# The last two query and key projections of the next image, moved from the head loop to the place before FF1

## The chip, the cores and the metric

One core of a Trainium2 chip runs the whole program. The metric is the device time of one execution, in microseconds (us). Three runs of the kernel before gave 2740.16, 2742.26 and 2742.55; their median is 2742.26.

## The reference

Eight images of 256 x 256 pass three stages. The first turns each into 256 tokens of width 256 by a wavelet gate and adds a class token, so a sequence has S = 257 tokens. The second is a tower of four attention layers (L = 4), the third a layer of routed experts. The change touches the second alone. One of its layers is, cut to what matters:

```python
qkv = h @ W_qkv[i]                       # 256 -> 3 x 16 heads x 64
q, k, val = jnp.split(qkv, 3, axis=-1)
kr = (r @ W_r[i]).reshape(s_len, H, DH)  # positions
AC = jnp.einsum('bqhd,bkhd->bhqk', q + u, k)
BD = jnp.einsum('bqhd,khd->bhqk', q + v, kr)
prob = jax.nn.softmax((AC + BD) * inv_sqrt_d, axis=-1)
vec = jnp.einsum('bhqk,bkhd->bqhd', prob, val).reshape(b, s_len, H * DH)
h = layer_norm(h + vec @ W_o[i], ln1_g[i], ln1_b[i])
ff = jax.nn.relu(h @ W_ff1[i] + b_ff1[i]) @ W_ff2[i] + b_ff2[i]
h = layer_norm(ff, ln2_g[i], ln2_b[i])
```

## The kernel before

**Numbers.** Every operand of a large product is held as two half-precision numbers, a rounded value (hi) and a remainder (lo). Three products stand for one (hi x hi, hi x lo, lo x hi), so a projection of 256 input channels onto 128 output rows is 6 matmuls.

**Order.** The attention stage runs 32 iterations, one for each image of each layer (8 images, 4 layers). All engines run their own instruction lists, and semaphores order them. In iteration g TensorE does, in this order:

1. the class-token scores (L1045), which need the class queries `qbd`;
2. a wait for `stack_in`, the 24 copies of this image's queries and keys;
3. the head loop, h = 0 to 15: scores of head h (L1054, L1055), a projection for the next image (`project`, L962), the transposes of head h-1 (L1010). After head 0's projection comes the variance of the second layer norm of the image before;
4. products with the values (`pv`, L1022), the transposes of sums (L1107), row sums and positions (L1118, L1119);
5. the residual and the output projection (L1129, L1134), the next image's value projections (`project_v`, L978) with the first layer norm's variance between the first and the second, then FF1 (L1155) and FF2 (L1164).

**The projections.** There are 16 slots s = 0 to 15 for an image; even ones are query chunks, odd ones key chunks. ScalarE evicts a query chunk to `rel[:, 0]` (`take_q`, L1179), VectorE a key chunk to `rel[:, 1]` (`take_k`, L1319), and GpSimd splits `rel` into hi and lo (`split_projection`, L858 and L860; semaphore `proj_lo`). In most iterations slot s is done in head s. In a closing iteration (last image of a layer, g = 7, 15, 23) eight products of positions come first and the slots follow, three in two heads.

**The stack.** `stack(at, part)` in SyncE's list waits for `proj_lo` (8 or 16) and then issues 12 copies (L721) of 128 KB that lay half of the heads of `rq` and `rk` out into `qs`, `kh` and `kl`.

**The weight chunks.** While it attends, the kernel splits the next layer's weights (or the experts') into hi and lo, in chunks of 128 KB: SyncE loads a chunk to one of two buffers `wf` (L762), GpSimd scales and splits it (L912 or L914, L920, L922), SyncE stores it (L766) and loads the chunk two further on, in `store_chunk`. A middle or closing iteration has 8 chunks, a first one of a layer 12. Centred chunks need a row mean first, which VectorE forms (`chunk_mean`, L1387 and L1389): chunks 0 and 1 ahead of the normalisation of the heads, and in a closing iteration also chunks 6 and 7, between the first layer norm and the FF1 evictions.

**SyncE's order in an iteration:** loads of chunks 0 and 1; stack part 0; store of the layer output; stack part 1; stores of all chunks but the last three; load of `vbd` (L743) and of the next image's input `hin` (L748); the last three stores; load of `hres` (L752). Everything waits in that order.

**FF1.** ScalarE and VectorE evict its 8 results in turns; the odd ones use `rel[:, 1]` (L1296) and the even ones `rel[:, 0]` (L1504) as temporary, so ScalarE first waits for `proj_lo` 16.

Of the kernel before, what the change touches and what calls it, by code (L numbers as in the profile page):

```python
# [21 lines left out]
ALU = mybir.AluOpType  # L22
# [542 lines left out]
def attention_stage(nc, io, keep):  # L565
# [12 lines left out]
    with ExitStack() as ctx:  # L578
# [91 lines left out]
        def slots(h, kind):  # L670

            if not kind.next:
                return ()
            if not kind.closing:
                return (h,)
            return tuple(i - NP for i in range((3 * h + 1) // 2, (3 * h + 4) // 2) if i >= NP)

        def position_slots(h, kind):
            return tuple(i for i in range((3 * h + 1) // 2, (3 * h + 4) // 2) if i < NP) if kind.closing else ()

        flat = lambda t: t[:, :, :, :].rearrange("p t k s -> p (t k s)")

        @block.sync
        def _(sp):
# [60 lines left out]
            def load_hin(g):  # L745

                hold(v_done, 4 * g + 4)
                sp.dma_start(flat(hin), io["hd"][(g + 1) % B]).then_inc(hin_in, 16)  # L748

# [4 lines left out]
            def body(at, l, b, kind):  # L754
# [37 lines left out]
                if kind.entry:  # L792
                    store_vcls(At(sp, l))
                    load_vbd(at.g)
                if kind.next:
                    stack(at1, 1)
                if kind is MIDDLE and b == B - 2:

                    for k in range(KC):
                        c = C_QKV + k * 3 * HD  # L800
                        load_w("w_qk_in", c, c + 2 * HD, l + 1)
                late = max(len(plan) - 3, 0)
                for c in range(late):
                    store_chunk(c)
                if kind.next:
                    if not after.entry:
                        load_vbd(at.g + 1)
                    if after.next:
                        load_hin(at.g + 1)
                for c in range(late, len(plan)):  # L810
                    store_chunk(c)
# [27 lines left out]
        def _(pool):  # L839
# [56 lines left out]

            def split_chunks(at, l, b, kind):

                n0 = chunks_before(at, l, kind)
                c = centred_before = 0  # L900
                for _, _, n, centred in chunk_plan(b, kind):
                    for _ in range(n):
                        i = c % 2
                        pool.reg_mov(count, n0 * 16 + 16 * (c // 2 + 1))
# [23 lines left out]
            def body(at, l, b, kind):  # L928
                at1 = At(pool, at.g + 1)
                for h in range(H):  # L930
# [8 lines left out]
                    if h == 9 and kind.ln2:  # L939
                        ln2_lo(at, (B if kind.entry else b) - 1)  # L940
                if chunk_plan(b, kind):
                    split_chunks(at, l, b, kind)

# [8 lines left out]
        def _(pe):  # L952
# [82 lines left out]
            def body(at, l, b, kind):  # L1035
# [105 lines left out]
                if kind.next:  # L1141
                    for u in range(1, 4):
                        project_v(at1, u)
                pe.wait_ge(z1_lo, at(2, 2))
                if kind.entry:
# [11 lines left out]
                if kind.entry:  # L1157
                    pe.wait_ge(w_sem["w_2_in"], atl(16, 0))
                for m_ in range(KC):
                    for c in range(FC):  # L1160
                        if m_ == 0:
                            pe.wait_ge(ff1_lo, at(8, c + 1))
                        for i, (a, m) in enumerate(TERMS):
                            r = mm(bank[4 + m_][:, 0:S], wcol(a, C_2, c, D, m_), hid[:, m, c, :], start=c + i == 0, stop=(c == FC - 1 and i == 2))  # L1164
                    r.then_inc(ff2_done, 1)
# [6 lines left out]
        def _(act):  # L1172
# [61 lines left out]
            def body(at, l, b, kind):  # L1234
# [54 lines left out]
                if kind.next:  # L1289
                    act.wait_ge(proj_lo, at1(16, 16))  # L1290
                for j in range(FC):
                    act.wait_ge(ff1_done, at(8, j + 1))
                    if j % 2:

                        act.wait_ge(ff1_lo, at(8, j - 1))
                        act.activation(rel[:, 1, :], bank[FB[j % 3]][:, 0:S], ACT.Relu, bias=par[:, BF1 + j:BF1 + j + 1], scale=1.0 / WS).then_inc(relu_ok, 1)  # L1296
                    act.activation(hid[:, 0, j, :], bank[FB[j % 3]][:, 0:S], ACT.Relu, bias=par[:, BF1 + j:BF1 + j + 1], scale=1.0 / WS).then_inc(ff1_hi, 1)
                if kind.next:
                    v_part(at1, 2)
                    v_part(at1, 3)  # L1300
                for m in range(KC):
                    act.wait_ge(ff2_done, at(2, m + 1))
# [8 lines left out]
        def _(v):  # L1311
# [79 lines left out]
            def body(at, l, b, kind):  # L1391
# [93 lines left out]
                if kind.next:  # L1485
                    v_part(at1, 1)
                if kind is CLOSING:
                    chunk_mean(at, l, kind, 6, 2)
                    chunk_mean(at, l, kind, 7, 3)

                def hidden_lo(j):
                    v.wait_ge(ff1_hi, at(8, j + 1))
                    if j % 2:
                        v.wait_ge(relu_ok, at(4, j // 2 + 1))
                        v.tensor_tensor(hid[:, 1, j, :], rel[:, 1, :], hid[:, 0, j, :], ALU.subtract).then_inc(ff1_lo, 1)  # L1495
                    else:
                        v.wait_ge(rel_ok, at(4, j // 2 + 1))
                        v.scalar_tensor_tensor(hid[:, 1, j, :], rel[:, 0, :], 1.0 / WS, hid[:, 0, j, :],
                                               ALU.mult, ALU.subtract).then_inc(ff1_lo, 1)

                for j in range(0, FC, 2):
                    v.wait_ge(ff1_hi, at(8, j + 1))
                    v.wait_ge(ff1_lo, at(8, max(j - 1, 0)))
                    v.tensor_scalar(rel[:, 0, :], bank[FB[j % 3]][:, 0:S], par[:, BF1W + j:BF1W + j + 1], 0.0, ALU.add, ALU.max).then_inc(rel_ok, 1)  # L1504
                    if j:
# [548 lines left out]
```

## Time and profile before

| | |
|---|---|
| median of 3 runs | 2742.26 us |
| profiled execution, own time | 2745.39 us |
| its span (first to last instruction) | 2743.6 us |
| TensorE matmuls busy | 2226.3 us (81%) |
| VectorE | 1816.4 us (66%) |
| ScalarE | 1611.9 us (59%) |
| GpSimd | 1188.4 us (43%) |
| mean granted TensorE clock | 0.952 of full |
| SyncE's queue of copies | 262.37 MB, 37.1% of 16 engines |
| one middle image, scores to scores | 67.65 us (890.15 to 957.80) |

Busy shares are means over stages with different limits, so they do not say what a change inside one stage is worth. A matmul record overlaps the next one: records of 257 columns last 0.27 us and follow each other at 0.11 us. Times of rows count from the span's start. In a row of a timeline stand start, duration, engine, line, operation, out<-in, count, and in brackets the idle time of the engine just before and what ended it.

### The profile page before, as it was taken

The numbers are of one execution on the slowest core, as the hardware profiler recorded it, in microseconds if no ns is written. First come the engines' busy times: TensorE is split into PE (matmuls) and PEld (weight loads), VectorE is DVE, ScalarE is ACT, GpSimd is POOL, SyncE is SP. The second block draws the span as 40 slices with busy tenths as digits, with TensorE's granted clock in tenths as the row PEclk, the third lists the DMA queues.
The fourth block names the chain that finished last, engine by engine and source line by source line (L and its number), as shares of the span: only waits on it lengthen the run. The fifth ranks groups of instructions, "written<-read, shape, count | busy, mean of one in ns | idle before, by whom it ended". The sixth has DMA issues, their size and how long they took to land. (4 is left out here: it accounts for less than half of the span.)

```text
span 2743.6 us, 61300 instructions
## 1 busy us (share of the span) xinstructions
PE 2226.3 (81%) x19212; PEld 1642.7 (60%) x19213; DVE 1816.4 (66%) x5470; ACT 1611.9 (59%) x5053; POOL 1188.4 (43%) x2202
## 2 busy tenths in 40 slices
PE   0159988899888989988988988898888889733995
PEld 0136666666666666666666666666666666522663
DVE  8727777777667777776677777776767677643333
ACT  2137766666566766766666666666666666611221
POOL 3035545554455555555455555444555455102002
PEclk9589999999999999999999999999999999965998
DMA  5333333345634333445443333454433333065002
GB/s 168 92 108 102 92 91 91 91 106 137 164 102 101 91 91 91 107 118 132 130 104 96 92 92 94 125 131 133 107 91 92 91 91 93 27 165 161 27 29 77
DMA packets 386322, 282.99 MB, mean 103 GB/s; under 512 B 44880, under 2 KB 360392, under 8 KB 385376
## 3 DMA queue, kind: packets, MB, share of 16 engines
q1 hardware_dynamic: 379552, 262.37, 37.1%
q10 hardware_dynamic: 4864, 12.68, 1.3%
q0 software_dynamic: 1600, 4.23, 0.5%
q8 instruction: 147, 2.41, 0.4%
q14 instruction: 159, 1.30, 0.1%
HBM read 120.30 MB, written 57.82 MB: 65 GB/s over the span
## 5 line engine op out<-in xcount | busy, mean ns | idle before, releaser
L1241 ACT ACTIVATE E<-E,nb 128x257 f32<-128x257 f32 x1024 | 512.1, 507 | 38.6 <-DVE nb L1409 38.4
L962 PE MATMUL bk<-hin,w_sb 128*128 128x257 f16 x3072 | 424.4, 274 | 19.2 <-ACT rel L1179 7.8
L1409 DVE CUSTOM_DVE_ANT_0 E<-bk,cb 128x257 f32<-128x257 f32 x1024 | 390.5, 419 | 69.0 <-PE bk L1055 68.2
L1371 DVE TENSOR_TENSOR pt<-bk,pt 128x512 f16<-128x512 f32 x512 | 354.2, 692 | 64.1 <-ACT pt L1228 57.8
L1010 PE MATMUL bk<-ident,E 128*128 128x128 f32 x2048 | 322.9, 280 | 85.3 <-ACT E L1241 61.5
L962 PEld LDWEIGHTS bk<-hin,w_sb 128*128 128x128 f16 x3072 | 294.9, 97 | 74.7 <-ACT rel L1179 12.5
L1010 PEld LDWEIGHTS bk<-ident,E 128*128 128x128 f32 x2048 | 221.8, 141 | 164.9 <-ACT E L1241 151.5
L1228 ACT ACTIVATE pt<-bk 128x512 f16<-128x512 f32 x512 | 305.9, 597 | 6.2 <-PE bk L1010 6.2
L914 POOL TENSOR_SCALAR wf<-wf 128x256 f32<-128x256 f32 x216 | 93.0, 431 | 455.6 <-DMA wf<-in_w_dram 285.3
L858 POOL TENSOR_SCALAR rq<-rel 128x257 f16<-128x257 f32 x256 | 104.7, 409 | 404.1 <-ACT rel L1179 403.7
L1054 PE MATMUL bk<-kh,qs 128*128 128x257 f16 x1024 | 254.8, 275 | 11.6 <-DMA kl<-rk 11.2
L1155 PE MATMUL bk<-hres,w_sb 128*128 128x257 f16 x1536 | 195.7, 280 | 75.9 <-DVE hres L1483 41.7
L1055 PE MATMUL bk<-kl,qs 128*128 128x257 f16 x1024 | 254.5, 275 | 0.0
L1022 PE MATMUL bk<-pt,vs 128*64 128x257 f16 x3072 | 227.3, 285 | 24.5 <-DVE x L1455 24.3
L1155 PEld LDWEIGHTS bk<-hres,w_sb 128*128 128x128 f16 x1536 | 142.0, 99 | 136.2 <-DVE hres L1483 57.3
L1241 ACT ACTIVATION_READ_ACCUMULATOR E<-E,nb 128x1 f32 x1024 | 203.1, 198 | 0.0
L1022 PEld LDWEIGHTS bk<-pt,vs 128*64 128x64 f16 x3072 | 154.1, 112 | 80.9 <-DVE x L1455 52.0
L1164 PE MATMUL bk<-pt,w_sb 128*128 128x257 f16 x1536 | 185.0, 274 | 17.4 <-DVE pt L1495 15.7
L922 POOL TENSOR_TENSOR wh<-wf,wh 128x256 f16<-128x256 f32 x264 | 182.0, 690 | 22.1
L1134 PE MATMUL bk<-o,w_sb 128*128 128x257 f16 x1536 | 180.7, 273 | 0.1
L860 POOL TENSOR_TENSOR rk<-rel,rk 128x257 f16<-128x257 f32 x256 | 169.5, 662 | 21.3
L860 POOL TENSOR_TENSOR rq<-rel,rq 128x257 f16<-128x257 f32 x256 | 168.3, 658 | 21.3
(270 smaller groups left out, 4381.4 us busy)
## 6 DMA issues: line engine op xcount, KB each, us to landing
qs<-rq SPq DMA_DIRECT2D x256, 128.5 KB, 3.5
kh<-rk SPq DMA_DIRECT2D x256, 128.5 KB, 3.3
kl<-rk SPq DMA_DIRECT2D x256, 128.5 KB, 3.5
wf<-in_w_dram SPq DMA_DIRECT2D x168, 128.0 KB, 2.7
w_split_dram<-wh SPq DMA_DIRECT2D x168, 128.0 KB, 2.2
w_sb<-w_split_dram SPq DMA_DIRECT2D x18, 1024.0 KB, 7.5
wf<-in_we_dram SPq DMA_DIRECT2D x96, 128.0 KB, 2.4
we_split_dram<-wh SPq DMA_DIRECT2D x96, 128.0 KB, 1.7
```

The costliest lines, as they stand in the source:

```text
L860: pool.tensor_tensor(dst[:, 1, j % NP, :], rel[:, s % 2, :], dst[:, 0, j % NP, :], ALU.subtract).then_inc(proj_lo, 1)
L962: r = mm(bank[4 + s % 2][:, 0:S], wcol(a, C_QKV, k, 3 * HD, chunk_at(s)), hin[:, m, k, :], start=i == 0, stop=i == 5)
L1010: r = pe.transpose(bank[2 + h % 2][:, (kt * QT + qt) * P:(kt * QT + qt + 1) * P], E[:, h % 2, qt, kt * P:(kt + 1) * P], ident[:, :])
L1022: mm(o[DH * s_:DH * (s_ + 1), 0:S], vs[:, a, kt, h * DH:(h + 1) * DH], pt[:, h, m, kt, :], start=kt + i == 0, stop=False)
L1054: mm(bank[qt][:, 0:S], q, kh[:, h, :], start=True, stop=False)
L1055: mm(bank[qt][:, 0:S], q, kl[:, h, :], start=False, stop=True).then_inc(s_done, 1)
L1155: r = mm(bank[FB[j % 3]][:, 0:S], wcol(a, C_1, k, DF, j), hmid[:, m, k, :], start=i == 0, stop=i == 5)
L1164: r = mm(bank[4 + m_][:, 0:S], wcol(a, C_2, c, D, m_), hid[:, m, c, :], start=c + i == 0, stop=(c == FC - 1 and i == 2))
L1228: act.activation(pt[:, h, 0, :, 0:IMG], bank[2 + h % 2][:, :].rearrange("p (k s) -> p k s", k=QT), ACT.Copy).then_inc(p_hi, 1)
L1241: act.activation(E[:, h % 2, qt, :], E[:, h % 2, qt, :], ACT.Exp, bias=nb[:, 2 * h + qt:2 * h + qt + 1], scale=-1.0, accum_out=sums[:, qt, ...
L1371: v.tensor_tensor(pt[:, h, 1, :, 0:IMG], bank[2 + h % 2][:, :].rearrange("p (k s) -> p k s", k=QT), pt[:, h, 0, :, 0:IMG], ALU.subtract).t ...
L1409: v.tensor_tensor_reduce(E[:, h % 2, qt, :], bank[qt][:, 0:S], cb[:, h, :], -SCORE, 3e38, ALU.add, ALU.min, nb[:, 2 * h + qt:2 * h + qt + ...
```

## The change

Slots 14 and 15 (`LATE`) leave the head loop on every engine. TensorE does them between the value projections and FF1 and waits for both evictions before FF2, which writes the same banks. ScalarE and VectorE evict them there. GpSimd splits them between weight chunks, ahead of the last three. In SyncE's list stack part 1 (and in one iteration of a layer the load of the next query and key weights) moves behind the first chunk stores and the loads of `vbd` and `hin`, and the `hin` load also waits for all 16 projections. FF1 uses `sq` in place of `rel` as temporary.

```diff
             if not kind.closing:
-                return (h,)
-            return tuple(i - NP for i in range((3 * h + 1) // 2, (3 * h + 4) // 2) if i >= NP)
+                return (h,) if h < LATE[0] else ()
+            return tuple(i - NP for i in range((3 * h + 1) // 2, (3 * h + 4) // 2) if NP <= i < NP + LATE[0])
...
+        LATE = (2 * NP - 2, 2 * NP - 1)
...
                 hold(v_done, 4 * g + 4)
+                hold(proj_done, 16 * g + 16)
                 sp.dma_start(flat(hin), io["hd"][(g + 1) % B]).then_inc(hin_in, 16)
...
-                if kind.next:
-                    stack(at1, 1)
-                if kind is MIDDLE and b == B - 2:
-
-                    for k in range(KC):
-                        c = C_QKV + k * 3 * HD
-                        load_w("w_qk_in", c, c + 2 * HD, l + 1)
                 late = max(len(plan) - 3, 0)
                 for c in range(late):
                     store_chunk(c)
...
                     if after.next:
                         load_hin(at.g + 1)
+                    stack(at1, 1)
+                if kind is MIDDLE and b == B - 2:
+
+                    for k in range(KC):
+                        c = C_QKV + k * 3 * HD
+                        load_w("w_qk_in", c, c + 2 * HD, l + 1)
                 for c in range(late, len(plan)):
                     store_chunk(c)
...
+                late = max(sum(n for _, _, n, _ in chunk_plan(b, kind)) - 3, 0)
                 for _, _, n, centred in chunk_plan(b, kind):
                     for _ in range(n):
+                        if c == late:
+                            late_splits()
...
-                if chunk_plan(b, kind):
-                    split_chunks(at, l, b, kind)
+                if kind.next:
+                    late_splits = lambda: [split_projection(at1, s) for s in LATE]
+                    if chunk_plan(b, kind):
+                        split_chunks(at, l, b, kind, late_splits)
+                    else:
+                        late_splits()
...
                     for u in range(1, 4):
                         project_v(at1, u)
+                    pe.wait_ge(sq1_ok, at(2, 2))
+                    pe.wait_ge(x1_ok, at(2, 2))
+                    for s in LATE:
+                        project(at1, s)
                 pe.wait_ge(z1_lo, at(2, 2))
...
+                if kind.next:
+                    pe.wait_ge(q_ok, at1(8, 8))
+                    pe.wait_ge(k_ok, at1(8, 8))
...
                 if kind.next:
-                    act.wait_ge(proj_lo, at1(16, 16))
+                    take_q(at1, LATE[0])
...
+                act.wait_ge(ff1_lo, at(8, 8))
                 for m in range(KC):
...
                 if kind.next:
                     v_part(at1, 1)
+                    take_k(at1, LATE[1])
                 if kind is CLOSING:
```

## Rows read from the trace of the kernel before

**Rows 1.** Windows; columns: length, busy PE, PEld, DVE, ACT, POOL, clock, DMA.

```profile
915.00:921.00 6.00, 5.36 (x52) 4.18 (x50) 5.30 (x23) 6.00 (x24) 3.68 (x8) 1.00 0.71 164
...
360.00:365.00 5.00, 3.89 (x34) 2.10 (x34) 3.02 (x9) 2.14 (x7) 3.14 (x6) 0.70 0.82 175
```

**Rows 2.** Timeline of ScalarE, the last two heads of the middle image.

```profile
918.58 0.48 ACT L1179 ACTIVATE rel<-bk,u 128x257 f32<-128x257 f32 x1
918.94 0.61 ACT L1228 ACTIVATE pt<-bk 128x512 f16<-128x512 f32 x1
...
919.51 0.53 ACT L1241 ACTIVATE E<-E,nb 128x257 f32<-128x257 f32 x1
```

**Rows 3.** Timeline of TensorE, the last transposes of that image.

```profile
920.68 0.66 PE L1010 MATMUL bk<-ident,E 128*128 128x128 f32 x4 [0.48 <-ACT E L1241]
```

**Rows 4.** Timeline of TensorE, value projections to the next image's heads.

```profile
939.44 4.05 PE L978 MATMUL bk<-w_sb,hin 128*128 128x512 f16 x18
944.56 4.24 PE L1155 MATMUL bk<-hres,w_sb 128*128 128x257 f16 x36 [1.07 <-DVE hres L1483]
...
957.80 0.28 PE L1054 MATMUL bk<-kh,qs 128*128 128x257 f16 x1
...
959.23 0.60 PE L1002 MATMUL bk<-t,mean_w 128*128 128x257 f32 x2
959.66 0.27 PE L1054 MATMUL bk<-kh,qs 128*128 128x257 f16 x1
```

**Rows 5.** Timeline of ScalarE, second layer-norm copy and head 1.

```profile
943.47 0.51 ACT L1288 ACTIVATE hres<-x,par 128x257 f16<-128x257 f32 x1 [0.30 <-DVE x L1480]
...
960.79 0.50 ACT L1241 ACTIVATE E<-E,nb 128x257 f32<-128x257 f32 x1
```

**Rows 6.** Timeline of VectorE, value remainder and head 1.

```profile
944.42 0.68 DVE L1325 TENSOR_TENSOR vs<-bk,vs 128x512 f16<-128x512 f32 x1
...
960.20 0.42 DVE L1409 CUSTOM_DVE_ANT_0 E<-bk,cb 128x257 f32<-128x257 f32 x1 [0.70 <-PE bk L1055]
```

**Rows 7.** Timeline of GpSimd, the split of slots 0 and 1.

```profile
893.29 0.41 POOL L858 TENSOR_SCALAR rq<-rel 128x257 f16<-128x257 f32 x1 [9.56 <-ACT rel L1179]
...
894.92 0.68 POOL L860 TENSOR_TENSOR rk<-rel,rk 128x257 f16<-128x257 f32 x1
```

**Rows 8.** SyncE's queue, first and last pair of stack part 1, two images.

```profile
921.56 1.26 SPq L721 DMA_DIRECT2D qs<-rq  x2
...
928.91 1.32 SPq L721 DMA_DIRECT2D kl<-rk  x2
...
2180.30 2.75 SPq L721 DMA_DIRECT2D qs<-rq  x2
...
2188.67 1.62 SPq L721 DMA_DIRECT2D kl<-rk  x2
```

**Rows 9.** Landing times: last four copies of part 1; all eight into qs.

```profile
DMA to landing us min/median/max: 3.4/3.5/3.7
...
DMA to landing us min/median/max: 2.6/2.9/4.0
```

**Rows 10.** Timeline of TensorE, the closing images.

```profile
722.04 4.05 PE L978 MATMUL bk<-w_sb,hin 128*128 128x512 f16 x18
...
1287.52 4.05 PE L978 MATMUL bk<-w_sb,hin 128*128 128x512 f16 x18
...
1846.35 4.05 PE L978 MATMUL bk<-w_sb,hin 128*128 128x512 f16 x18
...
1860.04 5.31 PE L1155 MATMUL bk<-hres,w_sb 128*128 128x257 f16 x30 [6.26 <-DVE rel L1504]
```

**Rows 11.** SyncE's queue, the load of chunk 7 in the closing images.

```profile
734.07 0.56 SPq L762 DMA_DIRECT2D wf<-in_w_dram  x1
...
1295.78 0.56 SPq L762 DMA_DIRECT2D wf<-in_w_dram  x1
...
1856.60 0.56 SPq L762 DMA_DIRECT2D wf<-in_w_dram  x1
```

More of the change, by code:

```diff
@@ L895, in ln2_lo, with split_chunks @@
                 pool.tensor_copy(hcls[:, :, :, b], hout[:, :, :, CLS]).then_inc(hcls_ok, 1)
-            def split_chunks(at, l, b, kind):
+            def split_chunks(at, l, b, kind, late_splits):
                 n0 = chunks_before(at, l, kind)
                 c = centred_before = 0
+                late = max(sum(n for _, _, n, _ in chunk_plan(b, kind)) - 3, 0)
                 for _, _, n, centred in chunk_plan(b, kind):
                     for _ in range(n):
+                        if c == late:
+                            late_splits()
                         i = c % 2
@@ L1295, in body @@
                         act.wait_ge(ff1_lo, at(8, j - 1))
-                        act.activation(rel[:, 1, :], bank[FB[j % 3]][:, 0:S], ACT.Relu, bias=par[:, BF1 + j:BF1 + j + 1], scale=1.0 / WS).then_inc(relu_ok, 1)
+                        act.activation(sq[:, 1, :], bank[FB[j % 3]][:, 0:S], ACT.Relu, bias=par[:, BF1 + j:BF1 + j + 1], scale=1.0 / WS).then_inc(relu_ok, 1)
                     act.activation(hid[:, 0, j, :], bank[FB[j % 3]][:, 0:S], ACT.Relu, bias=par[:, BF1 + j:BF1 + j + 1], scale=1.0 / WS).then_inc(ff1_hi, 1)
@@ L1494, in hidden_lo @@
                         v.wait_ge(relu_ok, at(4, j // 2 + 1))
-                        v.tensor_tensor(hid[:, 1, j, :], rel[:, 1, :], hid[:, 0, j, :], ALU.subtract).then_inc(ff1_lo, 1)
+                        v.tensor_tensor(hid[:, 1, j, :], sq[:, 1, :], hid[:, 0, j, :], ALU.subtract).then_inc(ff1_lo, 1)
                     else:
                         v.wait_ge(rel_ok, at(4, j // 2 + 1))
-                        v.scalar_tensor_tensor(hid[:, 1, j, :], rel[:, 0, :], 1.0 / WS, hid[:, 0, j, :],
+                        v.scalar_tensor_tensor(hid[:, 1, j, :], sq[:, 0, :], 1.0 / WS, hid[:, 0, j, :],
                                                ALU.mult, ALU.subtract).then_inc(ff1_lo, 1)
@@ L1503, in body @@
                     v.wait_ge(ff1_lo, at(8, max(j - 1, 0)))
-                    v.tensor_scalar(rel[:, 0, :], bank[FB[j % 3]][:, 0:S], par[:, BF1W + j:BF1W + j + 1], 0.0, ALU.add, ALU.max).then_inc(rel_ok, 1)
+                    v.tensor_scalar(sq[:, 0, :], bank[FB[j % 3]][:, 0:S], par[:, BF1W + j:BF1W + j + 1], 0.0, ALU.add, ALU.max).then_inc(rel_ok, 1)
                     if j:
```

## The prediction

> **What bounds the kernel now.** I read the windows of one middle image first, then the timelines of its engines, then SyncE's own queue, and last the three images that close a layer. The image taken begins at 890.15 us and repeats with small shifts in 27 others.
>
> In the second half of the head loop ScalarE has no idle time at all: 6.00 of 6 us busy against 5.36 for TensorE [rows 1]. The order in a pair of heads is two exponentials, then the eviction of the query projection, then the copy of probabilities. The eviction of projection 14 takes ScalarE from 918.58 to 918.94, a step of 0.36 us, and the last head's exponentials come behind it at 919.51 [rows 2]. TensorE in turn waits 0.48 us for that last exponential before its last transposes at 920.68 [rows 3]. So the last heads are paced by ScalarE, and the projections that TensorE does there lie beside its waits. What follows up to the first layer norm (key transposes, the products with the values, the output projection) hangs on that last exponential.
>
> Behind the value projections TensorE is idle. The last 18 of them start at 939.44 and last 4.05, so they end by the record at 943.49, and FF1 starts at 944.56 when the second layer-norm part is there [rows 4]. From 943.49 to the next image's first scores at 957.80 it is 14.31 us.
>
> **The change, part by part.**
>
> *Heads.* 12 matmuls, one ScalarE eviction and one VectorE eviction leave the loop in each of 31 images. TensorE's 12 x 0.11 = 1.3 us are no gain, since ScalarE paces. The gain is ScalarE's step, 0.36 us, and everything up to the layer norm comes that much earlier: 31 x 0.36 = -11.2 us. Bounds: 0 below (if another wait takes over), 1.3 us an image above (if TensorE did pace).
>
> *The hole before FF1.* The value projections can issue their successor some 0.17 before the recorded end, at 943.32. 12 matmuls at 0.11 (36 take 4.24 [rows 4]) end their issue at 944.65. FF1 started at 944.56, so FF1 loses under 0.1 us, and I count zero. ScalarE's query eviction starts when its second layer-norm copy ends at 943.98 (0.51 from 943.47 [rows 5]) and the product is in PSUM, about 944.2, done 944.65. VectorE's key eviction starts behind the value remainder of 944.42, 0.68 long, done by about 945.5 [rows 6]. Both are ready before the first FF1 product needs these engines. If that cover were gone, each would cost its 0.4 us in the FF1 chain.
>
> *GpSimd.* Its splits of projections 14 and 15 must come after chunk 4 (chunk 8 in a first image) and ahead of the next. From the first split's start to the end of the fourth instruction a pair takes 893.29 to 895.60, 2.31 us [rows 7]. It can start at about 944.8, so the last remainder is written at about 947.1; GpSimd has nothing else then, since the earlier chunks no longer stand behind 12 stack copies on SyncE's queue.
>
> *SyncE, the part that costs.* The second half of the stack is 12 copies of 128 KB, and SyncE issues them one by one. Today they start at 921.56 and the last starts at 929.57, ends at 930.22: 8.66 us for twelve, 8.01 from the first start to the last start [rows 8]; landing is 3.5 us after an issue starts [rows 9]. That now lies under the value products and is hidden by 24 us. After the change they start at 947.1 + 0.06 = 947.2, the last starts at 955.2 and lands at 958.7. TensorE waits for all 24 copies before an image's first scores, so these come at 958.7, not 957.8: 0.9 us late. The neighbours that this moves: the load of the next image's input (held now for the late projections, needed 12 us later), chunks 5 to 7 behind the stack, and the residual load. None of them is waited for in a middle image.
>
> Part of the 0.9 is slack. Before, head 0's projection and the variance stood 0.3 us behind the second layer norm's squares; now these are long done. Scores at 958.7, + 0.44 for four matmuls, + 0.66 projection, + 0.43 variance: head 1's scores at 960.23 against 959.66 [rows 4], + 0.57. VectorE reduces them at 960.77 instead of 960.20, and is done 0.43 later, 961.20 [rows 6], so ScalarE starts head 1 at 961.20 instead of 960.79 [rows 5]: + 0.41. From there ScalarE runs without a pause, so 0.41 stays. This image's twelve issues are among the shorter: another's last pair starts at 2188.67, 8.37 after its first at 2180.30, and ends at 9.99 [rows 8]. I take 0.5 for the mean. 28 images (all that are followed by scores, less the three closing ones) x 0.5 = +14.0 us. Bounds: 0 when a landing takes 2.6 (the quickest of this image's qs copies [rows 9]: scores at 957.8), and 1.5 to 1.8 with issues of 9.99 and landings of 4.0.
>
> *Closing images, the other part that costs.* In each of the three, VectorE forms the row means of chunks 6 and 7 ahead of its FF1 evictions. FF1 stops after three products and resumes when the second mean is there: chunk 7's load is issued at 1856.60 and FF1 resumes at 1860.04, 3.44 later, a stop of 6.26 us [rows 10, 11]. That load is issued behind the store of chunk 5, which now stands behind the second stack half. From the recorded end of the value projections: 3.7 to the last split, 8.66 for twelve issues, 0.06 wait, 0.56 for the store, 0.1 between, so 13.1 us. Today the load follows that end by 6.2 (1850.40 to 1856.60), 8.0 (726.09 to 734.07) and 4.2 (1291.57 to 1295.78) [rows 10, 11]. The differences are 6.9, 5.1 and 8.9: +20.9 us. Their stack half lands well inside this longer stop, so it costs nothing more. Bounds: 18 (all issues at 0.66 each, as the last pair's 1.32 [rows 8]) to 25.
>
> *Sum:* -11.2 + 14.0 + 20.9 = +23.7 us. The profiled execution took 2745.4 us (span 2743.6), 3.1 above the median of 2742.3; the sum is a difference, so the profiled one would go to 2769 and the median to 2766 us.
>
> The landing time carries the middle term, and here the pages can be weighed. The row has 3.4 to 3.7 us for the last four copies [rows 9]. The Trainium skill, "DMA: Bandwidth & Descriptors", section on the anatomy of one DMA, gives about 2.0 us plus the bytes at 436 GB/s, an estimate of 2.3 us for 128.5 KB; it is a fit for another issuing path. By it the scores would find the stack landed and the sum would be about +10. By the row it is +24, and I go by the row.
>
> **Rivals.**
>
> *The second half of the stack stays hidden.* Landing in 2.6 us or a slightly quicker issue suffices in this image, and then only heads and closing images count: -11.2 + 20.9 = +9.7, 2752 us. For it: 2.6 occurs, and no chunk traffic runs beside the copies any more. Against: the twelve copies are their own traffic, and the last of them land in 3.4 to 3.7. The page's rule above comes out here. Chance 0.16.
>
> *TensorE paces the last heads* (the faster side). Then the full 1.32 us leave each image, 31 x 1.32 = -40.9. With the closing term alone against it the time is 2722; with both, 2736. It is faster from 1.3 us an image on, where the saving passes 34.9 + 5.5 us over 31 images. For it: TensorE is 5.36 of 6 us busy [rows 1]. Against: it waits for ScalarE, which never pauses. Chance 0.07.
>
> *The clock falls more often.* In one image TensorE ran at 0.70 of its full clock over 5 us behind the last head, so part of it at 1.2 GHz and not 2.4 [rows 1]; what lay ahead were waits. That loses 5 x 0.30 = 1.5 us. The change makes TensorE idler in the two heads ahead of this stretch. If 24 more images fell, + 36 us: 2802. For it: the fall exists. Against: the image above has its waits there too and 1.00 of the clock in the last heads. Chance 0.09.
>
> *The closing images do not pay,* because something else holds FF1 there already: -11.2 + 14.0 = +3, 2745. Against: the order of the queues is fixed. Chance 0.06.
>
> *The late projections don't fit the hole,* FF1 later by their 1.3 us in every image: 2766 + 41 = 2807. Against: sum of the second part. Chance 0.04.
>
> **How the numbers follow.** About 5.5 us, 0.2%, is what a measurement of this kernel can tell from no change. The forecast, both waits, has 0.58 and gives 2766. Its own range is 2754 to 2785: low with 0.1 us an image and 20.9, high with 1.0 us an image and 25. The range of all, 2749 to 2790, takes in the hidden stack and leaves out the fallen clock, the late FF1 and the fast side. Slower by over 0.2% are the forecast, the hidden stack, the clock and the late FF1, together 0.87, of which I leave 0.01 to no change: 0.86. Faster: 0.06 of the 0.07, since that case ends close to the line. The rest, 0.08, is no change.
>
> **What would show it.** In the profile after: TensorE's first scores of an image are released by a stack copy, not preceded by FF2; SyncE's twelve issues start 3.6 to 3.8 us behind the value projections; the value projections end 0.3 to 0.4 us earlier from the scores; FF1 in closing images stops for about 13 to 14 us. The prediction is wrong if first scores still follow the class scores without a wait, or if the closing stop keeps its 5 to 8 us.

## The result, and the profile after

The kernel got slower: 2782.69 us in the median of four runs (2781.76 to 2784.18) against 2742.41 for the kernel before on the same chip. The ratio is 1.0146, with a 95% interval of 1.0128 to 1.0164: +40.3 us, where +23.7 was forecast. The time lies in the range that was given, and the direction is the one forecast. Two of the places are those named; a third, FF1, was counted at nothing, and the size is off by 17 us. The profiled execution took 2782.54 (span 2780.7), against a span of 2743.6 before: +37.1. TensorE's mean granted clock is 0.949 against 0.952.

I cut both traces at each image's first scores. A period has three parts: first scores to the end of the value projections (heads, output projection, layer norm), from there to the class scores (FF1 and FF2), and from the class scores to the next first scores. I call them the head part, the FF part and the distance of the scores. Means in us, worked out from the timelines:

| images | before | after | change in all |
|---|---|---|---|
| 15 middle | 53.70 + 13.72 + 0.78 = 68.20 | 53.03 + 14.33 + 1.49 = 68.85 | +9.8 |
| 3 middle, at a layer's seventh place | 53.84 + 14.14 + 0.78 = 68.76 | 52.69 + 14.31 + 0.91 = 67.91 | -2.6 |
| 4 first of a layer | 57.65 + 13.81 + 0.78 = 72.24 | 57.89 + 14.31 + 1.77 = 73.97 | +6.9 |
| 3 closing | 58.53 + 20.66 + 0.78 = 79.97 | 57.77 + 28.30 + 0.78 = 86.85 | +20.7 |
| 5 of the last layer | 53.40 + 13.77 + 0.78 = 67.95 | 52.59 + 14.31 + 1.43 = 68.33 | +1.9 |

These 30 periods hold +36.7 of the +37.1. The closing images hold +20.7, near the forecast +20.9. The others hold +16.0, where the forecast left +2.8 for them. Stretches of lower clock blur the means (three head parts of before are 54.9 to 55.3, eleven of the 15 lie between 53.32 and 53.35), so from here on I use the median of the 15 middle images: 53.35 + 13.72 + 0.78 = 67.90 before and 52.78 + 14.31 + 1.41 = 68.61 after. The middle part is the surprise: FF1 and FF2 take 0.6 us longer in these images and in the last layer's, 0.5 in the four first ones and 0.2 in the three at the seventh place.

TensorE after, one middle image, from the value projections to the next first scores [rows 4]:

```profile
950.39 4.05 PE L986 MATMUL bk<-w_sb,hin 128*128 128x512 f16 x18
954.28 1.49 PE L970 MATMUL bk<-hin,w_sb 128*128 128x257 f16 x12
955.61 4.29 PE L1167 MATMUL bk<-hres,w_sb 128*128 128x257 f16 x36
960.39 1.80 PE L1167 MATMUL bk<-hres,w_sb 128*128 128x257 f16 x12 [0.50 <-ACT pt L1312]
...
968.76 0.85 PE L1053 MATMUL bk<-rk,qbd 128*32 128x257 f16 x24
970.32 0.28 PE L1062 MATMUL bk<-kh,qs 128*128 128x257 f16 x1 [0.71 <-DMA kl<-rk]
```

The late projections fill the hole: FF1 starts 1.17 us behind the value projections' end, 1.07 before. The first scores now wait for a stack copy. The group of all such matmuls (1024, at one line) says how often, as us and times:

```profile
  DMA kl<-rk: 28.6, 27
```

Before, the same row is 11.2 us in one wait, which is the kernel's start; after, that first wait is 11.9. So 26 images show a wait for the stack, 16.7 us in all. In all 28 that are not closing ones the first scores come 0.05 us behind the landing of the last copy.

SyncE's queue in that image [rows 8], and the landings of its last three copies [rows 9]:

```profile
958.11 1.35 SPq L722 DMA_DIRECT2D qs<-rq  x2
...
965.25 1.62 SPq L722 DMA_DIRECT2D kl<-rk  x2
```

```profile
DMA to landing us min/median/max: 3.5/3.5/4.2
```

The first copy starts 3.67 us behind the value projections' end (forecast 3.70). The twelve take 8.76 (8.66). But TensorE waits for the slowest of them, 4.2, not for the median of 3.5 that I used.

What GpSimd and VectorE do beside FF1, each engine's timeline [rows 6, 7]:

```profile
955.78 0.41 POOL L859 TENSOR_SCALAR rq<-rel 128x257 f16<-128x257 f32 x1 [8.22 <-ACT rel L1194]
...
958.12 0.46 POOL L918 TENSOR_SCALAR wf<-wf 128x256 f32<-128x256 f32 x1
...
959.22 0.72 POOL L926 TENSOR_TENSOR wh<-wf,wh 128x256 f16<-128x256 f32 x1
...
961.11 0.67 POOL L926 TENSOR_TENSOR wh<-wf,wh 128x256 f16<-128x256 f32 x1
```

```profile
957.58 0.75 DVE L1515 SCALAR_TENSOR_TENSOR pt<-sq,pt 128x257 f16<-128x257 f32 x1
958.44 0.49 DVE L1521 TENSOR_SCALAR sq<-bk,par 128x257 f32<-128x257 f32 x1
958.84 0.57 DVE L1512 TENSOR_TENSOR pt<-sq,pt 128x257 f16<-128x257 f32 x1
959.33 0.89 DVE L1515 SCALAR_TENSOR_TENSOR pt<-sq,pt 128x257 f16<-128x257 f32 x1
960.74 0.49 DVE L1521 TENSOR_SCALAR sq<-bk,par 128x257 f32<-128x257 f32 x1 [0.52 <-ACT pt L1312]
961.14 0.92 DVE L1512 TENSOR_TENSOR pt<-sq,pt 128x257 f16<-128x257 f32 x1
961.98 0.42 DVE L1515 SCALAR_TENSOR_TENSOR pt<-sq,pt 128x257 f16<-128x257 f32 x1
```

In the kernel before the same remainders, in the same image, are:

```profile
947.74 0.42 DVE L1495 TENSOR_TENSOR pt<-rel,pt 128x257 f16<-128x257 f32 x1
948.08 0.42 DVE L1498 SCALAR_TENSOR_TENSOR pt<-rel,pt 128x257 f16<-128x257 f32 x1
...
949.90 0.42 DVE L1495 TENSOR_TENSOR pt<-rel,pt 128x257 f16<-128x257 f32 x1
950.24 0.62 DVE L1498 SCALAR_TENSOR_TENSOR pt<-rel,pt 128x257 f16<-128x257 f32 x1
```

and of GpSimd's work only chunk 7 lies beside one of them, the last. It begins with:

```profile
949.95 0.63 POOL L914 TENSOR_SCALAR wf<-wf 128x256 f32<-128x256 f32 x1 [3.89 <-DMA wf<-in_w_dram]
```

Remainders of 0.42 take 0.57 to 0.92 while GpSimd works, with gaps of at most 0.15 us, from 955.78 to 961.78; before, the one that lies beside chunk 7 takes 0.62. The whole trace says the same: of the 256 remainders of FF1 after, the 138 that lie beside no work of GpSimd take 0.43 or less, the 118 beside it 0.43 to 0.92, with a median of 0.75. The eviction that reads PSUM stays at 0.49 in its midst (958.44), and the remainder at 961.98, when GpSimd is done, is back at 0.42. ScalarE's next eviction waits for a remainder, and TensorE's next products wait for ScalarE (0.50 at 960.39, above): that is how the 0.6 us gets into the chain.

```profile
959.50 0.47 ACT L1311 ACTIVATE sq<-bk,par 128x257 f32<-128x257 f32 x1 [1.16 <-DVE pt L1512]
```

Last, the third closing image, on TensorE and on SyncE [rows 10, 11]:

```profile
1872.50 4.05 PE L986 MATMUL bk<-w_sb,hin 128*128 128x512 f16 x18
...
1893.95 4.97 PE L1167 MATMUL bk<-hres,w_sb 128*128 128x257 f16 x30 [14.08 <-DVE sq L1521]
```

```profile
1880.21 1.31 SPq L722 DMA_DIRECT2D qs<-rq  x2
...
1889.10 0.76 SPq L768 DMA_DIRECT2D w_split_dram<-wh  x1
1889.97 0.67 SPq L764 DMA_DIRECT2D wf<-in_w_dram  x1
```

The three closing images are alike. The load of chunk 7 is issued 13.42 us behind the value projections' end (forecast 13.1), and FF1 stops for 14.08 (forecast 13 to 14).

### The profile page after: what moved, and what is told of

The parts are those of the page before. It is cut to its first block and busy times, and to the rows that moved or that the text cites. A ratio compares the mean times of both kernels' runs of the same rounds, so it can differ in the third digit from the quotient of the medians.

```text
span 2780.7 us, 61394 instructions
## 1 busy us (share of the span) xinstructions
PE 2228.2 (80%) x19212; PEld 1646.1 (59%) x19213; DVE 1839.8 (66%) x5470; ACT 1616.0 (58%) x5053; POOL 1189.7 (43%) x2202
## 5 line engine op out<-in xcount | busy, mean ns | idle before, releaser
L1030 PE MATMUL bk<-pt,vs 128*64 128x257 f16 x3072 | 225.6, 283 | 23.7 <-DVE x L1471 23.6
L1179 PEld LDWEIGHTS bk<-pt,w_sb 128*128 128x128 f16 x1536 | 142.3, 97 | 67.6 <-DVE pt L1512 46.1
## 6 DMA issues: line engine op xcount, KB each, us to landing
qs<-rq SPq DMA_DIRECT2D x256, 128.5 KB, 3.2
kh<-rk SPq DMA_DIRECT2D x256, 128.5 KB, 3.3
kl<-rk SPq DMA_DIRECT2D x256, 128.5 KB, 3.6
```

The source lines that it names most:

```text
L1030: mm(o[DH * s_:DH * (s_ + 1), 0:S], vs[:, a, kt, h * DH:(h + 1) * DH], pt[:, h, m, kt, :], start=kt + i == 0, stop=False)
```

## The experiments

Two theories. **The prediction's:** the cost is the stack's place in SyncE's queue, twice: the wait at first scores, and the late load of chunk 7. **The rival,** formed on seeing the trace: outside the closing images the cost is GpSimd's work beside FF1, and the wait at first scores is mostly slack.

**Chunk 7's load ahead of the stack.** The kernel after, one more chunk of the closing images ahead of the late splits and the stack, in SyncE's and GpSimd's program alike:

```
-                late = max(len(plan) - 3, 0)
+                late = max(len(plan) - (2 if kind is CLOSING else 3), 0)
...
```

> The changed kernel, but in the three closing images chunk 5 is split and stored, and so chunk 7 loaded, ahead of the late splits and the second stack half; all other images unchanged. Theory (the row mean of chunk 7 on VectorE holds FF1, and its load stood behind twelve stack copies): the stop of FF1 in closing images falls from about 14 us to about 5 to 7, and the kernel loses 19 to 23 us against the changed one, to 2760 to 2764. Rival (closing images are longer because the late projections and their splits themselves are in the way there): less than 6 us, 2777 or more.

Measured: 2744.47 us, ratio 0.9997 (0.9984 to 1.0010), 38 us under the kernel after. TensorE in the third closing image:

```profile
1849.00 4.05 PE L986 MATMUL bk<-w_sb,hin 128*128 128x512 f16 x18
...
1854.21 4.37 PE L1167 MATMUL bk<-hres,w_sb 128*128 128x257 f16 x36
...
1868.70 0.28 PE L1062 MATMUL bk<-kh,qs 128*128 128x257 f16 x1 [1.13 <-DMA kl<-rk]
```

FF1's stop is gone altogether, not only shortened to what it was before: 28.30 becomes 13.83 from the value projections' end to the class scores, and the three images fall from 260.6 to 224.2 us, 16 below before. The other images stay (middle 68.67 in the median). So this cures the closing images, and the equality with before is a coincidence: a new gain of 16 covers a loss of 15 elsewhere.

**All chunks ahead of the late splits.** The kernel after again (its closing images as they were), with late = len(plan) in all others, so GpSimd does no chunk work beside FF1 there.

> The changed kernel, but in all images that are not closing ones all weight chunks are split and stored ahead of the late splits and the stack half, so GpSimd does nothing beside FF1 but the four late split instructions. Theory A (scores wait for the stack's landing, so a quicker FF1 wins nothing): FF1 and FF2, from the end of the value projections to the class scores, fall from 14.3 us to 13.8 or 13.9, the wait for the copies grows by as much, and the time stays within 4 us of 2783 or rises, up to 2790, if the last chunk's store and the vbd loads delay the first stack copy. Theory B (VectorE's FF1 remainders, slowed by GpSimd beside them, set the end): 0.4 to 0.5 us an image, 28 images, 11 to 15 us less, 2768 to 2772.

Measured: 2850.24 us, ratio 1.0375 (1.0345 to 1.0406); neither theory's number. SyncE in a middle image, whose value projections end at 984.48:

```profile
984.98 2.99 SPq L744 DMA_DIRECT2D vbd<-vbd_dram  x4
988.14 0.33 SPq L750 DMA_DIRECT2D hin<-hd_dram  x1
988.64 1.38 SPq L722 DMA_DIRECT2D qs<-rq  x2
...
996.22 2.14 SPq L722 DMA_DIRECT2D kl<-rk  x2
```

The last chunk's store, the four loads of vbd and hin now stand between the splits and the stack. The first copy starts 4.16 us behind the value projections' end instead of 3.67, and the twelve take 9.72 instead of 8.76. First scores come 3.52 us behind the class scores in middle images and 5.65 in first ones, where twelve chunks are ahead; the mean clock is 0.938. What is not in doubt is the middle part: it falls from 14.33 to 13.73, the value of before, though the two late splits still lie beside FF1's start. So the chunk work does the harm.

**Eight copies instead of twelve.** The kernel after without the four kl copies of the second half, so head scores use old low parts there; the number of copies that TensorE waits for is lowered to match:

```
+                        if dst is kl and part == 1 and not (isinstance(at.g, int) and at.g == 0):
+                            continue
...
```

> The changed kernel with the four copies into kl left out of the second stack half in all images but the first (those low parts of the keys are stale): eight copies instead of twelve behind the late splits. The wait of the first scores for a copy must vanish. If the wait costs in full what its record shows (0.62 us an image beyond the class scores' 0.78), 28 x 0.62 = 17 us less, 2766. If most of it is slack, as head 1 waited for other things before, 3 to 6 us less, 2777 to 2780.

Measured: 2766.99 us, ratio 1.0086 (1.0056 to 1.0116), 16 under after. First scores follow the class scores at 0.78 in every image; no wait is left. Of the 16, 8.9 are in the closing images (a shorter stack ahead of chunk 7's load). A middle image is 53.23 + 14.34 + 0.78 = 68.35 against 68.61. So a wait of 0.63 us costs 0.26: the head part grows back from 52.78 to 53.23. This run also gives the two other sizes alone. With no wait at the scores, the head part is 53.23 against 53.35 before: taking the two projections out of the heads is worth 0.12 us. And the lengthened FF1 is paid in full: 68.35 against 67.90.

**Before, with fewer matmuls in slots 14 and 15.** The kernel before, these two projections cut from 12 matmuls to 4 (two of the three hi and lo terms are left out), evictions as they were:

```
-                for i, (k, (a, m)) in enumerate((k, t) for k in range(KC) for t in TERMS):
+                terms = TERMS[:1] if s >= 2 * NP - 2 else TERMS
+                for i, (k, (a, m)) in enumerate((k, t) for k in range(KC) for t in terms):
...
```

> The kernel before, with only the hi x hi product in projections 14 and 15 (2 matmuls instead of 6 each; the two small terms are left out), everything else as it was. TensorE loses 8 x 0.11 = 0.9 us in the last two heads of each image, ScalarE and VectorE nothing. Theory (ScalarE paces the last heads): within 4 us of 2742. Rival (TensorE paces them): 0.9 x 31 = 27 us less, 2715.

Measured: 2740.94 us, ratio 0.9991 (0.9979 to 1.0003), the head part at 53.36. TensorE does not pace the last heads; that rival, which asked for 27 us less, falls.

**All chunks first, vbd between them.** The first experiment's kernel, with all chunks of middle images ahead of the late splits as in the second, but vbd loaded two chunks earlier, so that the stack is not pushed back by it.

> The kernel of e1_closing_load_first; beside it, in middle and last-layer images all chunks are split and stored ahead of the late splits, as in e2_chunks_before_splits, but with the vbd loads between the chunk stores and not behind them, so that the first stack copy need not be later; first images of a layer keep their order. FF1 should be short (13.7 us from the value projections to the class scores, as in e2, against 14.3), the stack should start within 0.4 us of e1's place. Theory (scores wait for landing, FF1 is behind it): the shorter FF1 gives nothing: within 5 us of e1's 2744. Rival (FF1 sets the end): 0.6 x 24 = 14 us less, 2730.

Measured: 2744.25 us, ratio 1.0005 (0.9992 to 1.0018). The FF part is 13.74, the scores' distance 1.94 where it was 1.42: the 0.6 us won in FF1 turns up as a wait at the scores. The stack's landing is fixed to the value projections' end; a shorter FF1 gives nothing as long as it stands.

**Three copies issued by ScalarE.** Again the first experiment's kernel; three of the four kl copies are issued by ScalarE in its gaps in FF1:

```
+                    if kind.next and j in (2, 4, 6):
+                        a, half = BY_ACT[j // 2 - 1]
...
+                        act.dma_start(kl[64 * half:64 * half + 64, NP + a:2 * NP:2, :],
+                                      rk[64 * a:64 * a + 64, 1, NP // 2:NP, :]).then_inc(stack_in, 16)
```

> The kernel of e1_closing_load_first; beside it, three of the twelve copies of the second stack half (into kl) are issued by ScalarE, one each behind FF1 evictions 2, 4 and 6, in gaps where it waits for VectorE. SyncE issues nine, 2.2 us less. Theory: the first scores no longer wait for a copy (0.78 us behind the class scores), and that is worth what e3_eight_copies showed outside the closing images, 7 to 9 us: 2735 to 2738. It fails if the issues on ScalarE stretch FF1 by more than 0.3 us an image.

Measured: 2745.15 us, ratio 1.0010 (1.0001 to 1.0020), the scores' distance 1.61. Nothing gained; the expectation failed.

**Both.** The last two together.

> e6 and e7 together: FF1 without chunk work beside it, and nine copies on SyncE's queue. Theory: only now does the shorter FF1 count, since the stack lands at about the same time as FF2 ends: e7's time less up to 0.5 x 24 = 12 us, 2723 to 2733, below both kernels. If the copies are still the later of the two, the time is e7's within 3 us.

Measured: 2755.73 us, ratio 1.0060 (1.0038 to 1.0081); failed too. SyncE's queue and ScalarE's queue in one image:

```profile
947.56 1.52 SPq L725 DMA_DIRECT2D qs<-rq  x2
949.13 2.50 SPq L725 DMA_DIRECT2D kh<-rk  x2
951.67 1.60 SPq L725 DMA_DIRECT2D qs<-rq  x2
...
955.21 0.71 SPq L725 DMA_DIRECT2D kl<-rk  x1
```

```profile
947.52 0.62 ACTq L1325 DMA_DIRECT2D kl<-rk  x1
948.87 0.60 ACTq L1325 DMA_DIRECT2D kl<-rk  x1
951.03 0.60 ACTq L1325 DMA_DIRECT2D kl<-rk  x1
```

SyncE's nine take 8.36 us, about as long as its twelve did: a pair lasts up to 2.50 instead of 1.3 to 1.6 while ScalarE's are under way. Over all images the nine take 8.65 in the median, twelve on one queue 8.8. A second queue moves the copies, and doesn't quicken them. The Trainium skill, "DMA: Bandwidth & Descriptors", section "Issuing engines are not separate DMA queues", says that DMAs issued from several engines run on the same 16 DMA engines; its rules for kernel authors add that only the sequencer's issue time is saved. The rows agree as far as the bandwidth goes; here not even issue time was saved.

**The stack cut in two.** Of the second half, the three chunks of slots that are ready early (8 to 13) go ahead of the late splits; only the last one, 12 copies of 32 KB, stays behind them.

```
+                if kind.next and not kind.closing and not kind.first:
+                    stack(at1, 1)
...
-                    stack(at1, 1)
+                    stack(at1, 2)
...
```

> The closing-load-first kernel with the second part of the query/key stack cut in two: the three chunks of slots that are ready early (8 to 13) are copied before the late splits, and only the last chunk (slots 14 and 15, 12 copies of a quarter of the bytes) behind them. Theory (what ends the wait of the first scores is the bytes copied behind the late splits): with a quarter of the bytes behind them the first scores no longer wait (0.78 us from class scores to scores, as in the kernel before), and the time is 7 to 8 us below the closing-load-first kernel: about 2736 to 2738 us. Rival (a copy costs the queue its fixed time whatever its size, so twelve small ones still take 12 x 0.6 us or more): scores still wait 1.5 us or more, 2744 to 2746 us.

Measured: 2747.05 us, ratio 1.0014 (1.0003 to 1.0025). SyncE in one middle image:

```profile
954.88 1.17 SPq L727 DMA_DIRECT2D qs<-rq  x2
...
961.20 1.24 SPq L727 DMA_DIRECT2D kl<-rk  x2
```

In middle images the scores wait no more (0.78), as the theory had it, and the median goes to 68.56, only 0.1 under the first experiment's. The total misses: a quarter of the bytes still costs 0.62 an issue, so the closing images, where all 24 stand in a row, have 3.78 at the scores, and the kernel's first scores come at 192.2 us instead of 185.4 to 187.3 in the kernels with 24 copies ahead of them, not 36.

**Cut in two and laid between the chunks.** The early copies stand between the chunk stores, and in middle images all chunks go ahead of the late splits.

> The split stack again, its early copies put between the stores of the chunks, and in middle images every chunk ahead of the late splits, so that GpSimd does no chunk work beside FF1. Theory (FF1 is 0.6 us longer an image only through GpSimd's work beside VectorE, and only bytes behind the late splits make scores wait): value projections' end to class scores 13.7 us, class scores to scores 0.8 us, in 18 middle images 11 us less than the split stack alone: 2723 to 2728 us. Rival (the late splits come too late behind the chunks, or the queue is full of copies and stores at the value projections' end): FF1 short, but scores wait 2 us or more, 2745 us or above.

Measured: 2736.28 us, ratio 0.9974 (0.9965 to 0.9984), short of the expected 2723 to 2728. FF part 13.82, scores 0.83: both mechanisms out of the way at once, and in middle images only (median 67.94). The closing images keep 3.92 at the scores, the start its 6 us.

**The same, the closing images' copies between their chunks too.**

```
+                    if kind.closing and c:
+                        stack(at1, 1, (0, 1, 2, 3) if c == 1 else (2 * c, 2 * c + 1))
...
```

> The interleaved split stack, with the early copies of the three closing images put behind the stores of chunks 1 to 5 instead of all twelve just ahead of hin. Theory (in the closing images 3.9 us from class scores to scores comes from twelve copies that the queue issues late, at 0.6 us each): class scores to scores back to 0.8 to 1.0 us there, 9 us less in all than the interleaved split stack: 2726 to 2729 us. Rival (the copies between the chunk stores delay the loads of chunks 6 and 7, and FF1 stops again): class scores to scores short, value projections' end to class scores 15 us or more, 2733 us or above.

Measured: 2728.73 us, ratio 0.9946 (0.9930 to 0.9963), as expected; the scores' distance in closing images is 0.78. The median middle image is 53.20 + 13.73 + 0.78 = 67.73 us, 0.17 under before. That is what the moved projections are worth once both of these costs are gone.

**Before, with the closing images' order alone.** No projection is moved. In closing images the second half of the stack stands behind the stores of chunks 0 to 5, hence behind the load of chunk 7, and behind hin's.

```
-                if kind.next:
+                if kind.next and not kind.closing:
                     stack(at1, 1)
...
-                late = max(len(plan) - 3, 0)
+                late = max(len(plan) - (2 if kind.closing else 3), 0)
...
+                if kind.closing:
+                    stack(at1, 1)
...
```

> The kernel before, changed only in the three closing images: there the second part of the query/key stack comes behind the stores of chunks 0 to 5 and the load of chunk 7 (and behind hin's load), as the closing-load-first kernel has it; every projection stays in the heads. Theory (the stop of FF1 in the closing images, 20.66 us from the end of the value projections to the class scores, comes from the stack's place in SyncE's queue alone and can be had without moving a projection): value projections' end to class scores 13.8 us, closing images 73 to 74.5 us instead of 80.0, the time 16 to 21 us below before: 2722 to 2726 us. What stands between this kernel and the closing-load-first one (2744) is then the price of moving the two projections. Rival (the chunk work of closing images is late for another reason, GpSimd's or the loads' own pace): less than 5 us, 2737 to 2743 us.

Measured: 2717.47 us, ratio 0.9902 (0.9886 to 0.9919), the fastest kernel of the study. SyncE in the first closing image:

```profile
722.06 0.56 SPq L762 DMA_DIRECT2D wf<-in_w_dram  x1
724.62 0.33 SPq L748 DMA_DIRECT2D hin<-hd_dram  x1
725.11 1.32 SPq L721 DMA_DIRECT2D qs<-rq  x2
...
732.66 1.57 SPq L721 DMA_DIRECT2D kl<-rk  x2
```

Chunk 7's load (first row) is issued 2.5 us ahead of the value projections' end at 724.54, where before it came 8.0 behind. FF1 doesn't stop: 13.19 instead of 20.66. The three images go from 239.9 to 217.5. Of the -26.1 us in span the other 3.7 go with fewer stretches of lower clock (mean clock 0.959, no head part of the 15 over 53.8); its median middle image is 67.86 against 67.90. The point for the question is the comparison with the first experiment, 2744.47: the same cure for the closing images, projections moved or not. Moving them costs 27 us, a few of which are clock again (by the medians a middle image costs 0.8, 12 us in 15). By class the 27 are 13.1 in 15 middle images, 6.7 in the closing ones, 5.3 in the first ones, and the rest elsewhere.

## Why the prediction was right, and where it was not

*The heads.* Forecast -0.36 us an image: ScalarE's step, with everything up to the layer norm that much earlier. The step came. In the run with eight copies, where no wait at the scores disturbs, the last exponential starts 29.52 us behind the first scores instead of 29.86, and the output projection 41.46 instead of 41.80 (medians of the 15 middle images). And cutting eight matmuls without the evictions changed nothing, so it is not TensorE's. What failed is "everything up to the layer norm": the value projections start only 0.12 earlier (47.45 instead of 47.57). (In the kernel after they end 0.57 earlier; the rest of that is the wait's slack.) What is missing is lost in the first half of the output projection. Timelines of TensorE, VectorE and GpSimd, first before, then after:

```profile
931.94 2.82 PE L1134 MATMUL bk<-o,w_sb 128*128 128x257 f16 x24
...
932.18 0.42 DVE L1380 TENSOR_TENSOR o<-x,o 128x257 f16<-128x257 f32 x1
```

```profile
942.68 3.04 PE L1142 MATMUL bk<-o,w_sb 128*128 128x257 f16 x24
...
942.92 0.59 DVE L1396 TENSOR_TENSOR o<-x,o 128x257 f16<-128x257 f32 x1
...
943.87 0.67 POOL L926 TENSOR_TENSOR wh<-wf,wh 128x256 f16<-128x256 f32 x1
...
943.99 1.17 DVE L1396 TENSOR_TENSOR o<-x,o 128x257 f16<-128x257 f32 x2
```

These remainders of the heads' outputs have two inputs in SBUF as well. Chunks 2 and 3 no longer stand behind the twelve copies, so GpSimd works on them here, from 940.74 to 944.54. In the kernel before, this half lasts 2.66 us to the start of the next in each of the 15 images; in the run with eight copies it is 2.88 in the median. That the chunks cause it is read from these rows; no run took them away from there. The term is about -4 us and not -11.2.

*The hole before FF1.* The matmuls fit: FF1 starts 0.1 us later, as said.

*GpSimd.* This is the step that failed. I asked only when the splits would be done, and wrote that GpSimd has nothing else then. I did not ask what its work would lie beside. In the kernel before, chunk 5 lay beside the value projections, chunk 6 in the gap before FF1's first remainder, and only chunk 7 beside FF1. Held back by the late splits, chunks 5 and 6 now run in one row behind them, and VectorE's remainders there take up to 0.92 us instead of 0.42. Counted as nothing, this is +0.6 us in the 15 middle images and the last layer's, less in the others, about +15 in the 28 that are not closing, the largest term outside the closing images. Taking the chunk work out of FF1 gave the 13.7 back in middle images in each of the five kernels that did it (13.73 to 13.82). The trace of before could have warned: of its remainders in FF1, the 83 that lie beside work of GpSimd take up to 0.90 us, the other 173 never more than 0.43. The Trainium skill, "SBUF — State Buffer", section on the two separate sides of SBUF, has the rule: VectorE and GpSimd share one pair of ports, and an operation of VectorE with two inputs in SBUF and one of GpSimd that reads SBUF shut each other out for the whole length of the one that came first. The rows agree: the remainders with two SBUF inputs lengthen, by up to 0.50, which is no more than one GpSimd operation lasts (0.40 to 0.72), and the eviction with one input from PSUM stays at 0.49.

*SyncE and the first scores.* Start and issues were right to 0.1 us. The landing was a median of 3.5, where that of the last copy counts: 3.3 to 4.4, in the median 3.84. The wait itself is smaller than forecast all the same, as FF1's lengthening hides most of it: 0.63 us in the median. And of it only 0.26 is lost, where I had 0.41 of 0.9: +7 us instead of +14.0. With chunks at rest in FF1 the wait is 1.94 - 0.78 = 1.16. So each of the two costs hides the other, and neither comes back in full when it alone is removed; the expectations of several experiments went wrong on that. One bound was added up too low: with issues of 9.99 and landings of 4.0 the prediction's own rows give about 2.1 us and not 1.5 to 1.8.

*Closing images.* Forecast +20.9, with the load 13.42 us behind and the stop 14.08 long. The FF part of the three grew by 22.9 us, and their head part shrank by 2.3, which leaves +20.7. What I had not seen: the stop that the kernel before already has comes from the same queue order and was worth 22 us to remove.

*The sum.* Heads -4, FF1 +15, scores +7, closing +20.7 make about +39; the span gives +37.1. The forecast was -11.2, 0, +14.0, +20.9. So the time fell inside the range partly by luck. Heads and scores were each wrong by about 7 us and the two errors cancel; the 16 us that the forecast lacks are the term that it did not have.

*The rivals.* A hidden stack: no, the scores of all 28 images hang on the last landing. The fit that the prediction cites from the Trainium skill, "DMA: Bandwidth & Descriptors", section on the anatomy of one DMA, is made for another issuing path; by it a copy of 128.5 KB takes an estimated 2.3 us. The last copies here took 3.3 to 4.4, and the measurement decides. TensorE as the pace: refuted by an experiment. The clock: its mean fell by 0.003; of the 31 images, windows of the stretch from 34 to 44 us behind first scores show a clock under full in seven before and six after, so it is not the cause. Closing images free of cost: no. Late projections that don't fit: no, 0.1 us.

## What to carry to other kernels

Ask of a moved operation not only whether it fits in its new place, but what it pushes aside and beside what that then lies: here GpSimd's chunk work slid by a few us into two stretches in which VectorE's remainders are in the chain. A wait on many copies goes by the slowest landing. And where an experiment's undoing gives nothing, look for a second cost just under the first before calling the first one innocent.

A stop that the kernel already has can be worth more than the change: the same rows that priced the loss in the closing images held 22 us of gain in SyncE's order.

## What the runs showed of the hardware that was not expected

A copy of 32 KB from SBUF to SBUF holds SyncE's queue for 0.62 us, one of 128.5 KB for 0.64 to 0.8; twelve take 7.56 and 8.8 us. A quarter of the bytes saves a seventh of the time. It lands sooner, though: 1.9 us behind its issue in the median instead of 3.0 to 3.5.

Twelve copies of 128.5 KB, 1.58 MB, take 8.7 to 9.8 us on one queue (median 8.8); with three of them on ScalarE's queue SyncE's nine still take 8.1 to 9.4 (median 8.65). Either way that is about 180 GB/s. Whether the DMA engines bind there or the queues hinder each other isn't settled by these runs.

VectorE's operation with two inputs in SBUF (128 x 257) takes 0.43 us or less when no work of GpSimd lies beside it and up to 0.92 beside it. All 128 evictions of FF1 with one input, from PSUM, take 0.49, beside GpSimd (90 of them) or not.
